# A decoder layer's token pipeline: six stages in place of eight, with another order on TensorE

## What was changed

Stage B is folded into A2 (flip of x1n, projection to queries), and C1 and C2 into one stage C; the flip of the attention's result and its projection by W_o go to stage T2. The phase has 37 steps. On TensorE the 64 weighted values of a tile stand in two runs of 32, with the projection to v, the flip of hrow, the projection by w_o and the shared expert's first product between them. The scores, which stood in two runs of 32 with one product between them, now have two flips, the products of the self-attention's output, a third flip, the shared expert's second product, the expert counts and the query projection between them. The flips of x1n and of att go to other halves of PSUM banks. ScalarE and VectorE have their operations in an order that follows this. The query bias is added by VectorE in the copy from PSUM, as it stands in both kernels.

The diff, cut to the stages, TensorE's step and the first operations of stage C on VectorE:

```diff
-        A0, A1, A2, B, T1, T2, C1, C2 = range(8)
-        STEPS = NT + C2
+        A0, A1, A2, T1, T2, C = range(6)
+        STEPS = NT + C
...
+            def weighted(st, first, last):
+                if st.on(T2):
+                    for c in range(first, last):
+                        for j in range(4):
+                            r = slice(PADW * j, PADW * (j + 1))
+                            done = mm(QQ[r, c * PADW:(c + 1) * PADW], v_s[r, st.par(T2), c, :], pr_t[r, c, :],
+                                      start=True, stop=True)
+                    if last == NP:
+                        done.then_inc(s["av_ps"], 1)
...
             def step(st):
                 if st.on(A1):
...
+                    features(st, QQ, 0, "q_ps")
...
+                    features(st, KK, 2, "k_ps")
-                if st.on(C1):
-                    st.wait("att_ok", C1)
...
-                    flip(S[:, 1, :], att, "attT_ps")
-                if st.on(A1):
-                    st.wait("kv_cp", B)
-                    project(TA[:, 0:D], xT, w_v, "v_ps")
-                if st.on(B):
...
-                    flip(TB, x1n, "x1T_ps")
-                if st.on(C1):
...
-                    project(S[:, 2, 0:D], attT, W_o, "Wo_ps", biased=True)
...
                 if st.on(T2):
...
-                    for c in range(NP):
-                        for j in range(4):
...
+                    weighted(st, 0, 8)
+                if st.on(A1):
+                    st.wait("kv_cp", T1)
+                    project(TA[:, 0:D], xT, w_v, "v_ps")
+                if st.on(C):
+                    st.wait("h_ok", C)
...
+                    flip(TB, hrow[:, st.par(C), :], "hT_ps")
+                if st.on(A2):
+                    st.wait("oT_ok", A2)
+                    project(S[:, 3, 0:D], oT, w_o, "wo_ps")
+                if st.on(C):
+                    st.wait("hT_ok", C)
+                    for f in range(2):
+                        for k in range(KC):
+                            mm(TB[:, f * P:(f + 1) * P], w_sgu[:, k, f, :], hT[:, k, :],
+                               start=(k == 0), stop=(k == KC - 1))
+                weighted(st, 8, NP)
+                if st.on(C):
+                    project(TB[:, D:D + E], hT, w_gate, "gu_ps")
...
+                if st.on(A2):
...
+                    project(TA[:], c_t[:, st.par(A2)], W_kv.rearrange("p k n d -> p k (n d)"), "kv_ps")
                 if st.on(T1):
...
                     scores(st, 0, 8)
                 if st.on(A2):
-                    mm(TA[:], c_t[:, st.par(A2), 0, :], W_kv[:, 0].rearrange("p n d -> p (n d)"), start=True, stop=False)
-                scores(st, 8, NP)
+                    st.wait("x1n_ok", A2)
...
+                    flip(QQ[:, D:2 * D], x1n, "x1T_ps")
                 if st.on(A0):
                     st.wait("xn_ok", A0)
...
                     flip(QQ, xn, "xT_ps")
...
+                if st.on(T2):
+                    st.wait("att_ok", T2)
...
+                    flip(S[:, 1, D:2 * D], att, "attT_ps")
+                if st.on(C):
+                    st.wait("act_ok", C)
...
+                    mm(TB[:, 0:D], act_s[:], w_sd[:], start=True, stop=True).then_inc(s["dn_ps"], 1)
...
+                if st.on(A2):
...
                     project(S[:, 1, 0:D], x1T, W_q, "Q_ps")
...
+                scores(st, 8, NP)
                 if st.on(A1):
                     st.wait("osq_ok", A1)
                     mm(S[:, 0, D:2 * D], headmask[:], osq[:], start=True, stop=True).then_inc(s["ms_ps"], 1)
...
+                if st.on(T2):
...
+                    project(S[:, 2, 0:D], attT, W_o, "Wo_ps", biased=True)
...
             def step(st):
+                if st.on(C):
+                    st.wait("Wo_ps", C)
+                    tt(row(st, C), row(st, C), S[:, 2, 0:D], ALU.add).then_inc(s["x2_ok"], 1)
+                    st.wait("x2_ok", C)
+                    nc.vector.bn_stats(st_c[:], row(st, C)).then_inc(s["st_c_ok"], 1)
+                    st.wait("st_c_ok", C)
+                    nc.vector.bn_aggr(mv_c[:], st_c[:]).then_inc(s["mv_c_ok"], 1)
```

More of the change, by code:

```diff
@@ L534, in scores, with features @@
                         done.then_inc(s["sc_ps"], 1)
+            def weighted(st, first, last):
[7 more added lines that the diff above has]
+                        done.then_inc(s["av_ps"], 1)
+            def features(st, bank, n, done):
+                for f in range(2):
+                    for c in range(KC):
+                        for k in range(KC):
+                            last = mm(bank[:, (f * KC + c) * P:(f * KC + c + 1) * P],
+                                      w_f[:, n + f, k, c * P:(c + 1) * P], xT[:, k, :],
+                                      start=(k == 0), stop=(k == KC - 1))
+                last.then_inc(s[done], 1)
             def step(st):
@@ L576, in step @@
                     st.wait("ao_ok", T2 + 1)
-                    for c in range(NP):
-                        for j in range(4):
[L579 to L592, removed]
+                    st.wait("x1T_ok", T1)
+                    weighted(st, 0, 8)
[4 more added lines that the diff above has]
+                    st.wait("h_ok", C)
+                    st.wait("acc_ok", C + 1)
+                    st.wait("pk_ok", C + 1)
+                    flip(TB, hrow[:, st.par(C), :], "hT_ps")
[4 more added lines that the diff above has]
+                    st.wait("hT_ok", C)
+                    for f in range(2):
+                        for k in range(KC):
+                            mm(TB[:, f * P:(f + 1) * P], w_sgu[:, k, f, :], hT[:, k, :],
+                               start=(k == 0), stop=(k == KC - 1))
+                weighted(st, 8, NP)
+                if st.on(C):
+                    project(TB[:, D:D + E], hT, w_gate, "gu_ps")
                 if st.on(A1):
@@ L610, in step @@
                     last.then_inc(s["s_ps"], 1)
+                if st.on(A2):
+                    st.wait("kv_cp", A2 + 1)
+                    st.wait("v_ok", A1)
+                    pe.wait_ge(c_in[st.par(A2)], st.dma(A2))
+                    project(TA[:], c_t[:, st.par(A2)], W_kv.rearrange("p k n d -> p k (n d)"), "kv_ps")
                 if st.on(T1):
@@ L642, in step @@
                     last.then_inc(s["o_ps"], 1)
-                if st.on(B):
-                    st.wait("attT_ok", C1)
+                if st.on(T2):
+                    st.wait("att_ok", T2)
+                    st.wait("attT_ok", T2 + 1)
                     st.wait("s_ok", A1)
-                    st.wait("x1T_ok", B)
-                    project(S[:, 1, 0:D], x1T, W_q, "Q_ps")
[L648 to L653, removed]
+                    flip(S[:, 1, D:2 * D], att, "attT_ps")
+                if st.on(C):
+                    st.wait("act_ok", C)
+                    st.wait("topi_ok", C)
+                    mm(TB[:, 0:D], act_s[:], w_sd[:], start=True, stop=True).then_inc(s["dn_ps"], 1)
+                    st.wait("mask_ok", C)
+                    st.wait("seen_ok", C + 1)
+                    mm(TB[:, D:D + E], before[:], mask_h[:], start=True, stop=False)
+                    mm(TB[:, D:D + E], ones_h[:], seen[:, st.par(C), :], start=False, stop=True).then_inc(s["pos_ps"], 1)
+                if st.on(A2):
+                    st.wait("s_ok", A1)
+                    st.wait("Q_cp", A2 + 1)
+                    st.wait("attT_ok", T2)
+                    st.wait("x1T_ok", A2)
+                    project(S[:, 1, 0:D], x1T, W_q, "Q_ps")
+                scores(st, 8, NP)
                 if st.on(A1):
@@ L657, in step @@
                     mm(S[:, 0, D:2 * D], headmask[:], osq[:], start=True, stop=True).then_inc(s["ms_ps"], 1)
[L658 to L664, removed]
+                if st.on(T2):
+                    st.wait("x2_ok", T2 + 1)
+                    st.wait("s_ok", A1)
+                    mm(S[:, 2, 0:D], ident[:], b_x[:, 3, :], start=True, stop=False)
+                    st.wait("attT_ok", T2)
+                    project(S[:, 2, 0:D], attT, W_o, "Wo_ps", biased=True)
             pipeline(pe, step)
@@ L773, in step @@
                     A_(tq[:], tiles(QQ[:, D:2 * D]), ACT.Identity, bias=f_b2[:, 0:1], scale=DK ** -0.5).then_inc(s["tq_ok"], 1)
+                if st.on(C):
+                    st.wait("v2_ok", C)
+                    rsqrt((r2[:, 0:1], r2[:, 1:2]), v2[:], eps[:, 1:2], 1.0, st, "ln_2_ok", "r2_ok", C)
                 if st.on(A1):
@@ L777, in step @@
                     A_(tk[:], tiles(KK[:, D:2 * D]), ACT.Identity, bias=f_b[:, 3:4]).then_inc(s["tk_ok"], 1)
[L778 to L783, removed]
+                if st.on(A1):
+                    st.wait("kp_ok", A1)
+                    st.wait("s_ps", A1 + 1)
+                    for m_ in range(2):
+                        last = A_(kblk[:, :, m_, :], kf[:].rearrange("p k (b l) -> p (k b) l", l=L), ACT.Identity,
+                                  scale=parmask[:, m_:m_ + 1])
```

(176 more changed lines are left out.)

159 lines of the change are left out of this document (23 added, 136 removed).

## The program it belongs to

```python
x = x + attn(layernorm(x))            # q, k, v; (q f1 + b1) * (q f2 + b2); chunks of 64; wo
x = x + xattn(layernorm(x), ctx)      # the line below
x = x + ffn(layernorm(x))             # rmsnorm, gate, top 4 of 32 experts, shared expert
...
Q = (q @ Wq.T + bq).reshape(bs, sl, H, HD)
...
score = jnp.einsum('bshd,bsgd->bshg', Q, K)        # 16 x 16 per token
weight = jax.nn.softmax(score, axis=-1)
attn = jnp.einsum('bshg,bsgd->bshd', weight, V).reshape(bs, sl, nf)
return attn @ Wo.T + bo
```

## Where the time went without the edit

| | before |
|---|---|
| three executions | 1133.21, 1136.27 and 3000.02 us, median 1136.27 us |
| the profiled execution | 1135.71 us, its span 1134.1 us |
| TensorE busy (matmul) | 905.9 us, 80% |
| VectorE busy | 674.8 us, 59% |
| ScalarE busy | 497.3 us, 44% |
| GpSimd busy | 436.7 us, 39% |

### Its profile

How to read it: one execution, slowest core, us unless ns; L and a number is a source line. 1 busy time by engine, 2 the same in 40 slices (tenths; PEclk the granted TensorE clock), 3 DMA queues, 4 the chain that set the end, 5 groups by cost and what they waited for, 6 DMA issues and landing times.

```text
span 1134.1 us, 38645 instructions
## 1 busy us (share of the span) xinstructions
PE 905.9 (80%) x14299; PEld 723.0 (64%) x14299; DVE 674.8 (59%) x2070; ACT 497.3 (44%) x1798; POOL 436.7 (39%) x485
## 2 busy tenths in 40 slices
PE   2563998979999989999999988644999999999200
PEld 2452776756777777778786865533888888888200
DVE  1132766757676777778787867851444444444598
ACT  1342544534554555546564643211555555555100
POOL 4000014323433434435343535671555555555200
PEclk9786998988998999999998998865999999999755
DMA  6997034520101101111110122411455445455597
GB/s 235 423 423 324 12 99 154 178 47 27 49 26 35 39 27 45 31 36 40 36 40 28 47 63 77 114 47 51 154 159 160 155 159 159 155 159 161 192 320 269
DMA packets 82675, 140.48 MB, mean 124 GB/s; under 512 B 14144, under 2 KB 67008, under 8 KB 80448
## 3 DMA queue, kind: packets, MB, share of 16 engines
q1 hardware_dynamic: 62272, 66.64, 19.2%
q0 software_dynamic: 17920, 37.84, 9.7%
q10 hardware_dynamic: 2304, 33.56, 7.0%
HBM read 62.29 MB, written 75.69 MB: 122 GB/s over the span
## 4 chain that ended last, share of the span: by engine, by line
PE 73%; DMA 9%; issue 7%; DVE 6%; POOL 4%; DVEq 0%; ACT 0%; SPq 0%; POOLq 0%; ACTq 0%
PE S L522 7%; PE S L724 7%; PE KK L709 6%; PE QQ L709 6%; PE KK L531 5%; PE QQ L546 5%; PE KK L546 4%; PE TA L622 4%; DMA c_t<-in_ctxT 4%; PE QQ L580 4%; DMA resid<-in_x 4%; PE S L607 3%; PE TB L662 3%; PE TA L630 3%; DVE w L1209 3%
## 5 line engine op out<-in xcount | busy, mean ns | idle before, releaser
L1267 POOL DMA_INDIRECT expert_rows<-hrow,slot x128 | 123.8, 967 | 217.5 <-DVE slot L1088 178.8
L1310 POOL DMA_INDIRECT results<-v_s,dcol x160 | 153.5, 959 | 135.4 <-issue 83.3
L1274 POOL DMA_INDIRECT token_lists<-tid,slot x128 | 123.0, 961 | 39.0 <-issue 39.0
L1282 POOL TENSOR_TENSOR resid<-resid,y 128x256 f32<-128x256 f32 x32 | 23.4, 730 | 230.5 <-DVE y L1020 210.9
L724 PE MATMUL S<-w,v_t 128*128 x320 | 102.1, 401 | 0.1
L531 PEld LDWEIGHTS KK<-w 32*32 32x32 f32 x4096 | 50.7, 120 | 67.2 <-issue 65.0
L531 PE MATMUL KK<-w 32*32 32x32 f32 x4096 | 61.0, 209 | 27.9 <-issue 27.7
L709 PE MATMUL KK<-w,kblk 128*128 x320 | 83.2, 383 | 0.0
L709 PE MATMUL QQ<-w,kblk 128*128 x320 | 83.2, 383 | 0.0
L1171 DVE COPY v_s<-S 128x256 f32<-128x256 f32 x160 | 67.9, 425 | 23.0 <-PE S L724 8.8
L546 PE MATMUL QQ<-xT,w 128*128 128x128 f32 x512 | 67.4, 287 | 0.5 <-ACT xT L744 0.5
(11 more groups left out here) (226 smaller groups left out, 2224.9 us busy)
## 6 DMA issues: line engine op xcount, KB each, us to landing
expert_rows<-resid ACTq DMA_DIRECT2D x16, 2048.0 KB, 30.8
soft<-expert_rows SPq DMA_DIRECT2D x160, 128.0 KB, 2.1
w<-results SPq DMA_DIRECT2D x32, 512.0 KB, 4.6
w<-in_w SPq DMA_DIRECT2D x5, 2048.0 KB, 10.5
c_t<-in_ctxT SPq DMA_DIRECT2D x32, 128.0 KB, 2.2
out<-soft SPq DMA_DIRECT2D x32, 128.0 KB, 3.5
resid<-in_x SPq DMA_DIRECT2D x3, 1024.0 KB, 17.8
results<-v_s,dcol POOLq DMA_INDIRECT x160
```

The costliest lines, as they stand in the source:

```text
L1267: gp.indirect_dma_start(out=expert_rows_d, out_offset=bass.IndirectOffsetOnAxis(ap=slot[:, st.par(C3), k:k + 1], axis=0), in_=hrow[:, st.p ...
L1274: gp.indirect_dma_start(out=list_d, out_offset=bass.IndirectOffsetOnAxis(ap=slot[:, st.par(C3), k:k + 1], axis=0), in_=tid[:, st.par(C3), ...
L1310: gp.indirect_dma_start(out=results_d, out_offset=bass.IndirectOffsetOnAxis(ap=dcol[:, st.par(SCATTER, 8):st.par(SCATTER, 8) + 1], axis=0) ...
```

## On the chip

New time over old: 0.9613, so faster.

The changed kernel takes 1090.9 us (median of four executions, 1089.39 to 1092.37), the kernel before 1135.62 us on the same chip. The ratio is 0.9613, with a 95% interval of 0.959 to 0.9636; an execution of the kernel before that took 3000.02 us is left out of it. The profiled execution has a span of 1089.0 us against 1134.1 us. All of it is in the token pipeline: from GpSimd's last send to the end there are 362.6 us before (771.5 to 1134.1) and 362.3 us after (726.7 to 1089.0).

A forecast was written before the change was run, and what follows sets the result against it. The prediction took TensorE, held up only by its instruction feed, to bound the token pipeline's full steps, and GpSimd's sends to pace its end: 1136 - 33 - 8 = 1095 us, range 1066 to 1128 us.

The forecast's parts named there:

- both of its terms: Token pipeline: 33 us saved from TensorE's issue waits in the full steps, 8 us from a shorter end.
- TensorE bounds the full steps, and no other engine holds it up: Full steps, 220 to 640 us: TensorE sets the time, its only waits being 30.6 us of "issue".
- The waits come from the feed of instructions: TensorE, runs of 64 to 128 tiny products: the instruction feed falls behind; long products between let it catch up.
- Three quarters of 44 us go, 33 us: Full steps: 30.6 us of issue waits in 420 us give about 44 us over 594 us; 33 us go.
- nothing else on the path changes: Whole kernel: beyond the 33 us and 8 us saved, no other change on the path was counted.
- Two steps fewer are worth 8 us, as GpSimd's sends are the pace of the end: Pipeline's end, TensorE busy 47.5 of 90 us: two steps fewer save only 8 us, since GpSimd's sends remain.
- The way to the other side: stage C in one step makes TensorE wait for the normalised row, 85 us: TensorE waits half the 5.3 us chain in 32 steps: 85 us added, 1180 us; slower by over 2%: chance 0.12.

## Review

### Why the time came out as forecast, and where the parts did not

The forecast was 1095 us (1066 to 1128), the kernel takes 1090.9 us. The main cause is the one that was forecast: runs of tiny 32x32 products stood so close together on TensorE that its instructions could not follow, and the change puts long products between them. In the full steps of the token pipeline (from the key features of the third tile to those of the last) TensorE's waits for nothing that the profile shows, "issue", fell from 40.9 to 2.8 us. With the six stages kept and the products put close together again, the kernel took 1151.8 us, as much as the kernel before on the same chip (1150.0 us); with eight stages kept and only the products set apart, it took 1092.3 us there. That the sum came within 5 us is in part luck: both of its terms missed, in opposite directions.

- *TensorE bounds the full steps, and no other engine holds it up.* Right of the kernel before, but for 4.3 us of short waits at the start of the full steps and 16.4 us for the first context tile. The changed kernel broke it: TensorE now waits 21.5 us for ScalarE's copy to attT, the flipped result of the attention among heads.
- *The waits come from the feed of instructions.* For a good half of them the trace shows it: 23.3 of the 40.9 us stop TensorE at one and the same place of every 256 instructions, and end when a packet of instructions has come in (the numbers are below). With the six stages and the products close together it is 28.7 of 32.8 us. For the 10.2 us ahead of the weighted values it is not shown: they stop at other places, and in that six-stage kernel they were gone, though the values stood in one run there too. A projection of 1.03 us put ahead of one run in each tile of the kernel before cost nothing (ratio 0.9948), though it added 34.1 us of work; behind it the waits of the scores fell from 22.6 to 12.1 us. A dense stretch of the kernel before, from the weighted values to the first half of the scores, has 228 products and as many weight loads, 456 instructions in about 4 us where it doesn't wait (1.28 + 0.70 + 0.21 + 1.12 + 0.75), some 112 per us. Over a step of 18.6 us, 400 products with their loads are 43 per us. So the peak is too high, not the mean.
- *Three quarters of 44 us go, 33 us.* The step that failed on size: the full steps gained 26.7 us. The 44 us are 43.3 by their own figures (30.6 us in 420, over 594), and 40.9 were there. More of these waits went than was taken, 38.1 us, and 5.9 us of the first context tile with them; but the sum said that nothing else on the path changes, and the new wait for attT gave 21.5 us back. In the changed kernel the flip of the attention's result starts only 0.9 us before TensorE comes to the query projection, which has to wait for its copy (503.69 to 504.60 us), and ScalarE squares another tile first. With flip and copy moved ahead, the wait fell to 0.3 us and the kernel took 1073.9 us. The sum also left out that a wait slows the work behind it: with eight stages and the products apart, TensorE was busy for 519.2 us over the same 11137 products that took 530.9 us in the kernel before, in a trace of another chip.
- *Two steps fewer are worth 8 us, as GpSimd's sends are the pace of the end.* This failed: the end, from the last key features to GpSimd's last send, is 20.1 us shorter (106.3 to 86.2 us). With two steps fewer GpSimd has 48 sends to issue in it in place of 61: six tiles of eight sends each, against almost eight tiles. In the kernel before the last three tiles' sends run without a wait for another engine (740.8 to 771.5 us), 10.1 to 10.8 us per tile; two tiles of that are 20 to 22 us, an estimate that would have been near. In the changed kernel GpSimd waits for VectorE's slots ahead of each tile, as its timeline shows for the last three (start us, us, idle before):

```profile
689.39 0.98 POOL L1264 DMA_INDIRECT expert_rows<-hrow,slot  x1 [4.00 <-DVE slot L1104]
...
703.69 0.98 POOL L1264 DMA_INDIRECT expert_rows<-hrow,slot  x1 [3.70 <-DVE slot L1104]
...
716.86 0.98 POOL L1264 DMA_INDIRECT expert_rows<-hrow,slot  x1 [2.58 <-DVE slot L1104]
```

  These tiles follow each other by 13 to 14 us. The middle one waits for the end of stage C's chain; for the last one VectorE itself waits 1.0 us for GpSimd's residual sum, which stands behind the sends of the tile before. So the chain and the sends set the pace together. The three kernels with eight stages end in 104 to 106 us, all with six in 86 to 89 us, whatever their products' order. A part of this is work that moved: in the full steps of the changed kernel TensorE did 11431 products, in those of the kernel before 11137.
- *The way to the other side: stage C in one step makes TensorE wait for the normalised row, 85 us.* It did not happen. The chain shrank from 5.3 to 3.0 us, and no full step waits for the row.

So the two terms, 33 and 8 us, measured 26.7 and 20.1 us, and the errors have opposite signs; the start of the pipeline gave 2.0 us back. The six stages gained about 17 us at the end and lost 15 us in the full steps (566.8 against 551.8 us with eight stages and the products apart, on another chip), which is why the change as a whole is worth no more than its spacing alone.

### What to carry to other kernels

An engine that is "busy" at 95% can still be short of instructions: waits with no releaser, mostly inside or right behind runs of the shortest operations, are the sign. To tell them from others, count the engine's instructions up to each wait: those of the feed stop at the same place of a block. The cure here was to put long operations that are there anyway between the runs. Such a wait costs more than its length, since the work behind it can run at a lower clock. When stages are folded together, look for the copy that now has too little work between its source and its reader: here moving one flip and one copy was worth another 16.6 us.

### What the runs showed of the hardware

**Instructions come in blocks, and TensorE stops at their borders.** The page of the changed kernel, part 3 (queue, kind, packets, MB, share):

```profile
q8 instruction: 120, 1.97, 0.9%
```

The kernel before has the same 120 packets and 1.97 MB, 16.4 KB each, and its trace has 30740 instructions of TensorE (products, weight loads and its sequencer's), 256 to a packet. Counted so, 21 of its 38 "issue" waits in the full steps, 23.3 of 40.9 us, stop TensorE 193 or 194 instructions past a multiple of 256; one wait in 128 would fall there by chance. 20 of these 21 end 1.1 to 1.5 us after a packet of this queue has come in. With the products close together in six stages it is 32 of 40 waits. From 60 to 800 us no two packets start closer together than 3.36 us in the kernel before and 3.39 us in the changed one. The kernel before has them in bunches, such as 516.4, 520.4 and 524.2 us and then 530.6 us, the changed kernel more evenly, such as 507.2, 513.7, 518.4, 525.1 and 532.4 us.

The Trainium skill, in "Runtime: NRT & Kernel Launch", section "Instruction fetch mechanics", has engines refill their instruction memory in blocks of 16 KiB, 256 instructions; the trace's packet size agrees. By that figure, an estimate, 256 instructions in 3.4 us are 75 per us, less than the 112 per us of the dense stretch and more than the mean of 43. The section calls the cost of crossing a block mostly hidden; in the changed kernel it is, with 2.8 us of waits, but with dense products at least 23.3 us were not, and the measurement decides. What sets the packets' spacing is not shown, nor what holds up the other waits: one of 3.5 us (179.1 to 182.6 us) fell where no packet of any queue moved.

**The clock after a wait.** In the kernel before, the two products of a context pass take 2.08 us behind the longest wait, and 1.13 us where it runs undisturbed, as at 522.18 us (start us, us, idle before):

```profile
233.30 0.33 PE L531 MATMUL KK<-w 32*32 32x32 f32 x7 [6.03 <-issue]
233.56 2.08 PE L622 MATMUL TA<-w,c_t 128*128 128x512 f32 x2
```

That is the lower level of TensorE's clock, 1.2 in place of 2.4 GHz (granted clock 0.50 from 233.3 to 236.0 us); over the full steps the granted clock is 0.93 before and 0.97 after.

**ScalarE stalls too.** The longer waits for attT come from ScalarE, which here is idle for 2.52 us ahead of its squares, with a releaser that the profile calls remote (start us, us, idle before):

```profile
217.45 0.38 ACT L838 ACTIVATE osq<-S 128x256 f32<-128x256 f32 x1 [2.52 <-remote]
217.73 0.37 ACT L751 COPY attT<-S 128x256 f32<-128x256 f32 x1
```

From 100 to 640 us there are five such waits, 10.1 us together. Four of them stand 129 of ScalarE's instructions apart, at the same places in both traces of this kernel; what releases them stays open.

**The kernel before differs from chip to chip.** It has medians of 1132.5, 1135.6 and 1150.0 us on three chips. The changed kernel has 1090.5 and 1090.9 us on the first two; on the third, where it did not run, eight stages with the products apart took 1092.3 us.
